# A graph network on one core: edge places worked out eight columns a group inside the second layer's message sum

## The diff under test

The stage `place_src` goes. A new stage, `count_keys`, only counts the keys by `src` (accumulated in one PSUM tile), writes the keys and their high digit out as rows, and makes the base of each count; beside it GpSimd scatters 60 gate columns. The places themselves are worked out in `tile_sums`, eight columns in each of the first 50 groups, between the additions of the message sum. The other gate columns are scattered beside the first layer's projection (18), the projection of the gate scores (15), the tiles of the first expert layer (128, four a tile) and the second layer's projection (35).

```diff
-GATE_FIRST, GATE_EACH = 176, 3
+GATE_FIRST, GATE_TABLE, GATE_SCORES, GATE_EACH, GATE_LAST = 60, 18, 15, 4, 35
+PLACED = 8
...
+    def count_keys(self, name, keys_dram, parts, cols, count, base, scatter):
...
+            @block.sync
+            def _(sp):
+                sp.dma_start(keys[:], keys_dram.rearrange("(p c) -> p c", c=cols)).then_inc(loaded, 16)
+                sp.wait_ge(rows_made, 1)
+                sp.dma_start(key_rows.rearrange("(q k) p -> k q p", q=pieces_n), rows_k[:]).then_inc(rows_out, 16)
+                sp.dma_start(hi_rows.rearrange("(q k) p -> k q p", q=pieces_n), rows_h[:]).then_inc(rows_out, 16)
+                sp.wait_ge(rows_out, 32)
+            @block.vector
+            def _(dve):
+                own = InOrder(dve, own_dve)
+                tt = nc.vector.tensor_tensor
+                own.fire(nc.vector.memset(zero[:], 0.0))
+                own.fire(nc.vector.memset(ones[:], 1.0))
+                dve.wait_ge(loaded, 16)
+                own.fire(nc.vector.tensor_copy(keyf[:], keys[:]))
+                self.split_keys(own, keys, quotient, hi, lo)
+                own(nc.vector.tensor_copy(hif[:], hi[:]))
+                dve.sem_inc(split, 1)
+                for n in range(chunks):
+                    at = slice(wide * n, wide * (n + 1))
+                    if n >= 2:
+                        dve.wait_ge(counted, n - 1)
+                    tt(hot_hi[n % 2][:], self.hi_wide[0:parts], bc(hi[:, at].unsqueeze(1), (parts, NP, wide)),
+                       ALU.is_equal).then_inc(built, 1)
+                    tt(hot_lo[n % 2][:], self.lo_wide[0:parts], bc(lo[:, at].unsqueeze(1), (parts, NT, wide)),
+                       ALU.is_equal).then_inc(built, 1)
+                    if n == 1:
+                        dve.wait_ge(rows_turned, 2)
+                        for q in range(pieces_n):
+                            own.fire(nc.vector.tensor_copy(rows_k[:, q, :], rows_ps[:, q * parts:(q + 1) * parts]))
+                            own.fire(nc.vector.tensor_copy(rows_h[:, q, :], turned_ps[:, q * parts:(q + 1) * parts]))
+                        own.join()
+                        dve.sem_inc(rows_made, 1)
+                dve.wait_ge(counted, chunks)
+                nc.vector.tensor_copy(by_lo[:], by_lo_ps[:]).then_inc(by_lo_in, 1)
+                dve.wait_ge(turned, 1)
+                nc.vector.tensor_copy(count[:], count_ps[:]).then_inc(totals_ready, 1)
+                dve.wait_ge(before_ready, 1)
+                own(nc.vector.tensor_tensor_scan(through[:], bc(zero[:], (NP, NT)), before[:, 0, :], 0.0, ALU.add, ALU.add))
+                own(tt(through[:], through[:], before[:, 0, :], ALU.subtract))
+                own(tt(base[:], through[:], before[:, 1, :], ALU.add))
+            @block.tensor
+            def _(pe):
+                pe.wait_ge(split, 1)
+                for of, to in ((keyf, rows_ps), (hif, turned_ps)):
+                    for q in range(pieces_n):
+                        last = nc.tensor.transpose(to[:, q * parts:(q + 1) * parts],
+                                                   of[:, q * row_parts:(q + 1) * row_parts], self.ident[0:parts, 0:parts])
+                    last.then_inc(rows_turned, 1)
+                for n in range(chunks):
+                    pe.wait_ge(built, 2 * (n + 1))
+                    for k in range(wide):
+                        last = nc.tensor.matmul(by_lo_ps[:], hot_lo[n % 2][:, :, k], hot_hi[n % 2][:, :, k],
+                                                start=(n == 0 and k == 0), stop=(n == chunks - 1 and k == wide - 1))
+                    last.then_inc(counted, 1)
+                pe.wait_ge(by_lo_in, 1)
+                nc.tensor.transpose(count_ps[:], by_lo[:], self.ident[0:NT, 0:NT]).then_inc(turned, 1)
+                pe.wait_ge(totals_ready, 1)
+                pe.wait_ge(rows_made, 1)
+                nc.tensor.matmul(before[:, 0, :], ones[:], count[:], start=True, stop=True)
+                nc.tensor.matmul(before[:, 1, :], self.upper[0:NP, 0:NP], count[:],
+                                 start=True, stop=True).then_inc(before_ready, 1)
+            @block.gpsimd
+            def _(pool):
+                prepare, some = scatter(pool, r)
+                prepare()
+                some(0, GATE_FIRST)
+        return key_rows, hi_rows
...
-        stack, r = self.stage("prep")
-        with stack:
-            place = r.sb("place", [NP, self.src_cols], I32)
-            self.place_keys("place_src", A["src"], NP, self.src_cols, *self.src_keys, place, self.src_places,
-                            lambda pool, r: self.scatter_gate(pool, r, 0, GATE_FIRST))
+        self.src_rows_of = self.count_keys("count_src", A["src"], NP, self.src_cols, *self.src_keys,
+                                           lambda pool, r: self.scatter_gate(pool, r, 0, GATE_FIRST))
...
+            if aside is not None:
+                @block.gpsimd
+                def _(pool):
+                    prepare, some = aside(pool, r)
+                    prepare()
+                    some(0, NODES)
...
+            hot_hi = [r.sb(f"hot_hi{h}", [NP, NP, many], BF16) for h in range(2)]
+            hot_lo = [r.sb(f"hot_lo{h}", [NP, NT, many], BF16) for h in range(3)]
+            key_row = [r.sb(f"key_row{h}", [NP, many, NP], I16) for h in range(2)]
+            hot_t = [r.sb(f"hot_t{h}", [NP, many, NP], BF16) for h in range(2)]
+            here = [r.sb(f"here{h}", [NP, NT, many + 1]) for h in range(2)]
+            run = [r.sb(f"run{h}", [NP, NT, many + 1]) for h in range(2)]
+            pieces = [r.sb(f"pieces{h}", [NP, 2, NT, many], BF16) for h in range(2)]
+            goes_on, picked = r.sb("goes_on", [NP, NT, many + 1]), r.sb("picked", [NP, many, NT])
+            here_ps = [r.ps(f"here_ps{h}", [NP, many, NT]) for h in range(2)]
...
+            @block.sync
+            def _(sp):
+                sp.dma_start(keys[:], A["src"].rearrange("(p c) -> p c", c=cols)).then_inc(loaded, 16)
+                for m in range(chunks):
+                    if m >= 2:
+                        sp.wait_ge(compared, many * (m - 1))
+                    sp.dma_start(key_row[m % 2][:], bc(key_rows[many * m:many * (m + 1), :].unsqueeze(0), (NP, many, NP)))\
+                      .then_inc(keys_in[m % 2], 16)
+                    if m >= 2:
+                        sp.wait_ge(ranked, m - 1)
+                    sp.dma_start(hot_t[m % 2][:], bc(hi_rows[many * m:many * (m + 1), :].unsqueeze(0), (NP, many, NP)))\
+                      .then_inc(turned_in[m % 2], 16)
+                sp.wait_ge(placed, 1)
+                sp.dma_start(self.src_places, place[:]).then_inc(saved, 16)
+                sp.wait_ge(saved, 16)
...
+                def index(n):
+                    if n >= ring:
+                        act.wait_ge(summed, GROUP * (n - ring + 1))
+                    nc.scalar.copy(picks[n % ring][:], e.index[:, bass.ds(GROUP * n, GROUP)]).then_inc(index_in, 1)
+                def copy_here(m):
+                    act.wait_ge(counted, m + 1)
+                    if m >= 2:
+                        act.wait_ge(run_ready, m - 1)
+                    nc.scalar.copy(here[m % 2][:, :, 1:].rearrange("p t k -> p k t"), here_ps[m % 2][:]).then_inc(here_in, 1)
+                for n in range(ring - 1):
+                    index(n)
+                copy_here(0)
                 def group(i, h, n, warm, last):
-                    if warm:
-                        act.wait_ge(summed, GROUP * n - GROUP * ring + GROUP)
-                    nc.scalar.copy(picks[h][:], e.index[:, bass.ds(GROUP * n, GROUP)]).then_inc(index_in, 1)
+                    if n + ring - 1 < e.groups:
+                        index(n + ring - 1)
+                    if n < chunks:
+                        act.wait_ge(run_ready, n + 1)
+                        if n >= 2:
+                            act.wait_ge(ranked, n - 1)
+                        nc.scalar.copy(pieces[n % 2][:, 0], run[n % 2][:, :, 0:many]).then_inc(rounded, 1)
+                    if n + 1 < chunks:
+                        copy_here(n + 1)
                 groups(e.groups, ring, group)
             @block.tensor
             def _(pe):
+                def count_here(m):
+                    pe.wait_ge(built, 2 * (m + 1))
+                    if m >= 2:
+                        pe.wait_ge(here_in, m - 1)
+                    for k in range(many):
+                        last = nc.tensor.matmul(here_ps[m % 2][:, k, :], hot_hi[m % 2][:, :, k], hot_lo[m % 3][:, :, k],
+                                                start=True, stop=True)
+                    last.then_inc(counted, 1)
+                def rank_column(m):
+                    pe.wait_ge(hot_in, m + 1)
+                    pe.wait_ge(cut, m + 1)
+                    if m >= 2:
+                        pe.wait_ge(picked_up, m - 1)
+                    for k in range(many):
+                        for q in range(2):
```

(166 more changed lines are left out.)

## The program it belongs to

```python
edge_index = jnp.stack([src, dst])
x = x + _L0_gnn_ref(_layernorm(x), edge_index, ...)
x = x + _L0_ffn_ref(_layernorm(x)[None], ...)[0]        # 8 experts, top 2
x = x + _L1_gnn_ref(_layernorm(x), L1_gnn_W1, L1_gnn_W2, L1_gnn_b, src, dst)
x = x + _L1_ffn_ref(_layernorm(x)[None], ..., L1_ffn_edge_index)[0]
...
x = x + _L3_gnn_ref(_layernorm(x), edge_index, edge_attr_18, ...)   # softmax over the edges of each src

def _L1_gnn_ref(feat, W1, W2, b, src, dst):
    out_deg = jnp.maximum(segment_sum(ones, src, n), 1.0)
    in_cnt = segment_sum(ones, dst, n)
    t1 = feat @ W1
    msg = t1[src] + feat[src] * feat[dst] @ W2
    msg = msg / (jnp.sqrt(out_deg[src]) * jnp.sqrt(out_deg[dst]))[:, None]
    agg = segment_sum(msg, dst, n)
    ...
```

## Baseline

| what | value |
|---|---|
| median of 3 executions | 6791.22 us (6782.47 to 6797.58) |
| the profiled execution, its own time | 6780.17 us |
| its span in the profile | 6778.5 us |
| mean granted TensorE clock | 0.777 |
| busy: TensorE, VectorE, ScalarE, GpSimd | 62%, 51%, 26%, 47% |

### Its profile

One profiled execution on the slowest core, in us unless ns is written; L12 is line 12 of the kernel. 1 busy time (PEld: TensorE's weight loads), 2 busy tenths in 40 slices (PEclk: granted clock), 3 DMA queues, 4 the chain that ended last, 5 costly groups with the idle time before them and its releaser, 6 DMA issues. The chain is left out here.

```text
span 6778.5 us, 73150 instructions
## 1 busy us (share of the span) xinstructions
PE 4177.7 (62%) x19320; PEld 3158.0 (47%) x19320; DVE 3476.5 (51%) x9078; ACT 1796.1 (26%) x5509; POOL 3166.3 (47%) x2990
## 2 busy tenths in 40 slices
PE   3444366617727764444984788863199806888865
PEld 3344244416614433443763455533188703666554
DVE  7685266631134444464223788864211125888833
ACT  2120255502200002111111677761122201232211
POOL 0382477525447760574760445420477323555400
PEclk9999677758956556566997778776599958999877
DMA  2212344305623330111112656530266534555400
GB/s 76 84 63 69 100 129 130 87 21 169 186 74 103 103 90 4 18 20 29 25 17 82 179 171 190 171 118 19 68 191 201 158 77 117 147 144 145 113 11 25
DMA packets 438985, 664.87 MB, mean 98 GB/s; under 512 B 177069, under 2 KB 310418, under 8 KB 436295
## 3 DMA queue, kind: packets, MB, share of 16 engines
q0 software_dynamic: 153952, 354.45, 20.0%
q1 hardware_dynamic: 263834, 287.63, 13.4%
q10 hardware_dynamic: 20800, 18.09, 0.9%
HBM read 598.14 MB, written 61.67 MB: 97 GB/s over the span
## 5 line engine op out<-in xcount | busy, mean ns | idle before, releaser
L1667 POOL DMA_INDIRECT L2g_edges_other<-L2g_table,L2g_edges_picks x416 | 396.4, 953 | 558.7 <-PE L2g_edges_sum_ps L1832 227.8
L1667 POOL DMA_INDIRECT L3g_edges_other<-L3g_table,L3g_edges_picks x416 | 426.9, 1026 | 434.9 <-PE L3g_edges_sum_ps L1832 173.0
L1667 POOL DMA_INDIRECT L0g_edges_other<-L0g_other,L0g_edges_picks x416 | 429.6, 1033 | 237.8 <-issue 114.6
L1488 PE MATMUL L1g_edges_sum_ps<-L1g_edges_other,L1g_edges_hot 128*125 128x257 f32 x832 | 390.1, 621 | 187.5 <-DMA L1g_edges_other<-L1g_rows,L1g_edges_picks 107.3
L1464 POOL DMA_INDIRECT L1g_edges_other<-L1g_rows,L1g_edges_picks x416 | 406.0, 976 | 195.8 <-issue 111.5
L1767 ACT ACTIVATE L2g_edges_other<-L2g_edges_other 128x64 f32<-128x64 f32 x1664 | 402.3, 333 | 0.1
L875 POOL DMA_INDIRECT L1f_gat_edges_other<-L1f_gat_other,L1f_gat_edges_record x256 | 257.0, 1004 | 309.6 <-DMA L1f_gat_edges_record<-gate_records 228.8
L1488 PEld LDWEIGHTS L1g_edges_sum_ps<-L1g_edges_other,L1g_edges_hot 128*125 128x125 f32 x832 | 222.9, 295 | 354.5 <-DMA L1g_edges_other<-L1g_rows,L1g_edges_picks 205.5
L1832 PE MATMUL L2g_edges_sum_ps<-L2g_edges_other,L2g_edges_hot 128*125 128x260 f32 x832 | 339.3, 540 | 12.3 <-ACT L2g_edges_other L1767 6.6
L1522 DVE TENSOR_TENSOR L1g_sums<-L1g_sums,L1g_edges_sum_ps 125x257 f32 x416 | 176.0, 423 | 299.1 <-PE L1g_edges_sum_ps L1488 290.1
L1832 PE MATMUL L0g_edges_sum_ps<-L0g_edges_other,L0g_edges_hot 128*125 128x264 f32 x832 | 292.8, 496 | 55.6 <-DVE all_XT L2003 38.1
(11 more groups left out here) (911 smaller groups left out, 10262.8 us busy)
## 6 DMA issues: line engine op xcount, KB each, us to landing
L2f_experts_tiles_w1s<-in_L_ffn_W SPq DMA_DIRECT2D x34, 1024.0 KB
L2f_experts_tiles_w2s<-in_L_ffn_W SPq DMA_DIRECT2D x34, 1024.0 KB
L0f_experts_tiles_w1s<-in_L_ffn_W SPq DMA_DIRECT2D x34, 512.0 KB
L0f_experts_tiles_w2s<-in_L_ffn_W SPq DMA_DIRECT2D x34, 512.0 KB, 4.3
L2g_edges_kinds<-to_dst_types SPq DMA_DIRECT2D x26, 512.0 KB
L0g_edges_hot_t<-to_dst_local_rows SPq DMA_DIRECT2D x13, 1000.0 KB
L2g_edges_hot_t<-to_dst_local_rows SPq DMA_DIRECT2D x26, 500.0 KB
L3g_edges_hot_t<-to_src_local_rows SPq DMA_DIRECT2D x26, 500.0 KB
```

Source lines behind the costliest of these rows:

```text
L1488: nc.tensor.matmul(sum_ps[k % 4][:], hot[h][:, k, :], other[h][:, k, :], start=True, stop=True)\
L1667: pool.indirect_dma_start(other[h][:, k, 0:rows_w], None, table, bass.IndirectOffsetOnAxis(ap=picks[h][:, k:k + 1], axis=0)).then_inc(gath ...
```

## Measured

Faster: a run takes 3.0% less time than it did.

| | before | after |
|---|---|---|
| median | 6786.85 us (6778.43 to 6797.58) | 6577.39 us (6568.18 to 6582.99) |
| ratio, with its 95% interval | | 0.9695 (0.9681 to 0.971) |
| span of the profiled execution | 6778.5 us | 6574.1 us |
| mean granted TensorE clock | 0.777 | 0.773 |

The change saves 209 us; 146 us had been forecast. Two stretches carry it. First, the rows that answer to the earlier trace rows: the new counting stage and the message sum (length, then PE, PEld, DVE, ACT, POOL busy with their instructions, then granted clock, share of transfer time, GB/s).

The account below looks back on a forecast made before the run. Two engines were taken to hold the early stage, and GpSimd's gathers to pace the message sum until VectorE and TensorE pass them. 249 - 83 - 22 = 144 us off 6791 is about 6647 us; predicted 6645 us, range 6575 to 6720.

Parts of the forecast that it names:

- the early stage's gain: Early stage of 361 us, held until VectorE and GpSimd both end, becomes 112 us: 249 us gained, all on the path.
- the picture of the message sum: Second layer's message sum, 540 us: VectorE at 518 and TensorE at 577 us pass GpSimd; 615 us, 83 us given back with loading.
- neither half alone could shorten it: Early stage: removing only VectorE's 255.8 us or only GpSimd's 297 us of scatters would not shorten its 361 us.
- The scatters elsewhere: Gate scatters under three projections and, four a tile instead of three, in the first experts: estimated cost 22 us for all.
- The two busy times that were forecast too high: In the message sum VectorE was to rise from 237 to 518 us and TensorE from 390 to 577 us.
- a clock that stays: Message sum: TensorE needs 577 us if its granted clock of 0.59 doesn't rise.
- the 25 us that the prediction added for half-sized instructions: Message sum: half-sized VectorE instructions in twice the number add perhaps 25 us to about 493 us, making 518 us.
- The strongest way to a slower kernel: Message sum: two engines wait in turn instead of overlapping, over 16 us a group, 832 us, about 6850 us; slower: 0.05.

## Review

### Why the prediction was right on the early stage's gain and too dear on the message sum

The kernel became faster, 6577 us, against a forecast of 6645 us with a range from 6575 us, so the result lies 2 us inside the range. The forecast of the early stage's gain held; the picture of the message sum did not, and its term was two and a half times too large.

- **The main cause of the outcome.** The early stage that worked out the places by `src` was held to its end by VectorE's chain, and behind it by GpSimd's 176 scatters, whose last one ended at 554.1 us in the trace before, 59 us before GpSimd's next instruction. Moving both shortened the stage by 254.0 us. With the places moved and the scatters put back, the kernel took 6695.55 us and the stage was only 106 us shorter, its end set by the scatters; with the scatters moved and the places put back it took 6792.17 us and the stage kept its length (617.4 us at its mark, 616.7 us before). So the step "neither half alone could shorten it" was right for the scatters and wrong for the places: even at their old price the 176 scatters need 297 us of the stage's 361, and beside the light counting one costs 1.36 us, not 1.69 us. The forecast of 249 us for both was good.
- **The scatters elsewhere.** Forecast 22 us, measured 12.4 + 3.7 = 16 us (first layers, then the second layer's projection); the kernel that only spread them showed the same 16 us by its marks.
- **The step that failed: the message sum.** It was to give back 83 us (75 us in its groups, 8 us in its start), since VectorE's 518 us and TensorE's 577 us were thought to pass GpSimd's pace and to hand to and fro. It gave back 31.6 us: 24.4 us in its groups (552.9 us instead of 528.5 us from the first to the last summing matmul) and 7.2 us around them. GpSimd kept the pace: every gather still started about 0.3 us after the one before had ended, while TensorE waited 72.6 us for gathered rows and VectorE 104.5 us for TensorE. With 156 us of VectorE's comparisons left out, the sum shortened by 3.3 us only, from 552.9 to 549.6 us. In all five kernels with the places in the sum its length was the gathers' busy time plus 118 us.
- **The two busy times that were forecast too high.** TensorE's came to 468 us of 555 us: its 832 summing matmuls fell from 390.1 to 340.6 us, while the granted clock of the stretch rose from 0.59 to 0.67, and the matmuls of the places took 91.2 + 63.7 us instead of 97.6 + 89.6 us; the forecast had counted on a clock that stays. VectorE's came to 449 us, 212 us more than before, though the one-hots for counting are now built twice (39 us in the counting stage, 45.5 us in the sum). The rows of its instructions in the stretch add up to 561 us, so many of them overlap at their ends; the 25 us that the prediction added for half-sized instructions, without a row behind them, do not show in its busy time.
- **What the 24 us inside the sum are.** The gathers themselves grew from 406.0 to 434.5 us of GpSimd time, and all but 4 us of that reached the sum's length. A gather that starts while VectorE runs the new scan or the float32 one-hot build lasts until about 0.83 us after that instruction's end: 41 in the scan took 1.32 us on average and 49 in the build 1.33 us, against 0.95 us beside no VectorE instruction. With the scan left out (31 us of work) the sum shortened by 6.5 us, with the scan, the bfloat16 one-hots and the turn left out (101 us) by 13.3 us, and without the 250 KB row loads not at all (555.0 us). By the Trainium skill, page SBUF — State Buffer, section Who interferes with whom, a VectorE instruction with two inputs in SBUF contends with a GpSimd instruction that reads SBUF. The same section of the Trainium skill says that of two instructions that contend, the one that comes first keeps the shared port pair for its whole length and the other is blocked. The trace agrees on GpSimd's side: scan and build have two SBUF inputs, and gathers that met them took up to 1.97 us, while all 103 that started inside an addition, one of whose inputs lies in PSUM, took 0.95 to 0.96 us. That VectorE is blocked in its turn does not show: the build took 1.19 us on average before and after. The growth that is left without scan, bfloat16 one-hots and turn, about 11 us, lies by the timeline in gathers that now start earlier inside the float32 build; no run isolated it.
- **The strongest way to a slower kernel**, VectorE and TensorE waiting for each other in turn at 16 us a group, didn't come: a group took 552.9 / 52 = 10.6 us.

### What to carry to other kernels

When two engines work in one stage, read from the trace when each of them ends. Moving the work of the one that ends last gains only as far as the other's end, and moving the other's alone gains nothing. Here the one half was worth 84 us, the other cost 13 us, and both together gave 209 us. Before filling a stage that one engine paces, don't add up the busy times of the others as if they competed for its pace; ask what the filling does to the pacing engine, here which VectorE instructions a gather on GpSimd can run into. A comparison of the stage's length with the pacing engine's busy time over a few variants tells whether it is still the one.

### What the runs showed of the hardware that was not expected

How long a gather sat on GpSimd depended on which VectorE instruction it met at its start, not on how busy VectorE was: 0.95 us inside the additions with one input in PSUM, 1.08 us at most inside a comparison of 0.35 us, 1.32 us on average inside a scan of 225 elements, up to 1.97 us inside a build of 1000 float32 elements. The kernel before had it too, in its early stage, where two of the 176 scatters alone took 39 us. One started inside the scan of 10,000 elements and lasted until 0.8 us after it. The other started inside a row of 50 VectorE instructions that followed one another without a gap and lasted until 0.8 us after its end, though the two scatters before it, in the same row, had taken 1.09 and 1.33 us.

```profile
434.02 16.21 POOL L547 DMA_INDIRECT gate_records<-place_src_gate_pairs,place_src_gate_place  x1 [4.87 <-issue]
...
456.12 22.75 POOL L547 DMA_INDIRECT gate_records<-place_src_gate_pairs,place_src_gate_place  x1 [0.31 <-issue]
```

And the summing matmuls became cheaper while TensorE had more to do: 621 ns on average before, 571 ns after, at granted clocks of 0.59 and 0.67. No run separates the clock from the rest.
